# A cross-attention and mixture FFN kernel: tile 3 normalised ahead of batch 1's context scaling, a router product and the context flip moved later

### What does this kernel compute?

```python
# x, ctx: (4, 512, 512) float32
xq = quant_dequant_act_1x128(_layernorm(x))   # fp8 e4m3 grid, one scale per row and 128 columns
cq = quant_dequant_weight_128x128(ctx)        # one scale per 128x128 block
x = x + einsum('emk,enk->emn', xq, cq)
xt = _layernorm(x).reshape(2048, 512)
probs = softmax(xt @ w_router)                # 128 experts
topk_p, topk_idx = top_k(probs, 4)
topk_w = topk_p / (sum(topk_p) + EPS)
basis = silu((xt @ w_gate).reshape(T, 8, 256)) * (xt @ w_up).reshape(T, 8, 256)
p = amplitudes[..., 0]**2 + amplitudes[..., 1]**2
mix = p / (sum(p, -1) + EPS)
mixed = einsum('tek,tki->tei', mix[topk_idx], basis)
out = einsum('teh,te->th', mixed @ w_down, topk_w * expert_scale[topk_idx])
out = out + silu(xt @ s_gate) * (xt @ s_up) @ s_down
return x + out
```

### What was edited?

In tile 2 ScalarE does norm2(3) before it scales the context of batch 1, VectorE does z_lo(3) before it masks context tiles 4 and 5, and SyncE issues the transposes of tile 3's z before those of context tiles 4 and 5. The router product of tile 2 moves from the third expert pair of tile 1 to the fourth. The flip of the context maxima moves from the shared pair of tile 2 to the start of its first expert pair, and their spread one group later. VectorE finishes tile 0 ahead of all four context maxima.

```diff
 # SyncE
+                if t == 2:
+                    turn_z(3)
                 for c in early:
                     turn_ctx(c)
-                if 2 <= t + 1 < TILES:
+                if 2 <= t + 1 < TILES and t != 2:
                     turn_z(t + 1)
                 for c in late:
                     turn_ctx(c)
 # ScalarE
                 if t == 2:
+                    norm2(3)
                     for c in range(NB, 2 * NB):
                         scale_ctx(c)
                 if t == 1:
                     split_w(10)
                 abs_shared(t)
-                if front:
+                if front and t != 2:
                     norm2(t + 1)
 # TensorE
                 if t == 2:
                     shared[3] = lambda: down(0)
-                    shared[6] = lambda: [attend(u, 0), flip_ctx(1)]
                 if front:
                     shared.setdefault(6, lambda: attend(u, 0))
                     shared[7] = lambda: attend(u, 1)
...
                 if t == 2:
-                    zero[4] = lambda: spread_ctx(1)
+                    zero[0] = lambda: [coefs(2), flip_ctx(1)]
+                    zero[5] = lambda: spread_ctx(1)
...
                 third = {}
-                second = {6: lambda: route(u)} if front else {}
+                second = {6: lambda: route(u)} if front and t > 1 else {}
+                if t == 1:
+                    third[1] = lambda: route(2)
 # VectorE
                 combine(t, 0)
...
+                if t == 2:
+                    z_lo(3)
                 for c in early:
                     mask_ctx(c)
                 if t > 1:
                     scale_out()
                     finish(s)
-                if front:
+                if front and t != 2:
                     z_lo(u)
...
                 if t == 1:
+                    scale_out()
+                    finish(0)
                     for c in range(NB, 2 * NB):
-                        if c == NB + 1:
-                            scale_out()
-                            finish(0)
                         max_ctx(c)
```

### Where does the old version spend its time?

How to read it: one execution, slowest core, us unless ns; L and a number is a source line. 1 busy time by engine, 2 the same in 40 slices (tenths; PEclk the granted TensorE clock), 3 DMA queues, 4 the chain that set the end, 5 groups by cost and what they waited for, 6 DMA issues and landing times.

```text
span 576.5 us, 7855 instructions
## 1 busy us (share of the span) xinstructions
PE 534.0 (93%) x2576; PEld 254.6 (44%) x2576; DVE 395.6 (69%) x1123; ACT 235.6 (41%) x345; POOL 204.2 (35%) x236
## 2 busy tenths in 40 slices
PE   0349999989899999999999999999999999999997
PEld 0124444444344444444444444444444444444445
DVE  6977899898875777768474777776674747463322
ACT  4687886437134242323433342423334333423210
POOL 2541152625713135635414134735314141311111
PEclk9999999999899999999999999999999999999999
DMA  8724431022313213222123121224121311111110
GB/s 301 264 92 146 156 120 28 19 49 62 65 29 95 71 38 92 55 52 47 40 59 106 29 51 42 56 55 56 41 51 28 58 35 28 47 27 38 28 38 18
DMA packets 68184, 39.05 MB, mean 68 GB/s; under 512 B 55216, under 2 KB 55984, under 8 KB 68144
## 3 DMA queue, kind: packets, MB, share of 16 engines
q1 hardware_dynamic: 68144, 38.56, 25.6%
HBM read 21.24 MB, written 4.19 MB: 44 GB/s over the span
## 4 chain that ended last, share of the span: by engine, by line
PE 72%; DVE 8%; issue 3%; POOL 3%; ACT 1%; DMA 0%; SPq 0%; DVEq 0%; POOLq 0%; ACTq 0%
PE up L1029 28%; PE gate L1029 28%; PE even L1059 9%; DVE x L1302 2%; PE odd L1011 2%; DVE gate_up L1519 1%; PE odd L951 1%; PE even L951 1%; DVE part L1394 1%; POOL hid L601 1%; DVE down_lo L1519 1%; POOL rstd L569 1%; ACT down_hi L675 0%; POOL ctx_in L557 0%; DVE hid L1386 0%
## 5 line engine op out<-in xcount | busy, mean ns | idle before, releaser
L1029 PE MATMUL gate<-gate_up,zT_hi 128*128 128x512 f16 x592 | 176.7, 380 | 0.0
L1029 PE MATMUL up<-gate_up,zT_hi 128*128 128x512 f16 x592 | 176.6, 380 | 0.0
L744 ACT ACTIVATE silu<-gate,w_back 128x512 f32<-128x512 f32 x74 | 50.6, 686 | 185.4 <-PE gate L1029 184.8
L1029 PE MATMUL up<-gate_up,zT_lo 128*128 128x512 f16 x296 | 112.7, 381 | 0.0
L1029 PE MATMUL gate<-gate_up,zT_lo 128*128 128x512 f16 x296 | 112.4, 380 | 0.0
L1029 PEld LDWEIGHTS gate<-gate_up,zT_hi 128*128 128x128 f16 x592 | 58.1, 100 | 66.3 <-issue 1.1
L1394 DVE SCALAR_TENSOR_TENSOR part<-up,coef,silu 128x256 f32<-128x256 f32 x126 | 55.0, 478 | 44.3 <-PE up L1029 39.6
L1029 PEld LDWEIGHTS up<-gate_up,zT_hi 128*128 128x128 f16 x592 | 57.1, 98 | 63.3 <-issue 0.3
L604 POOL TENSOR_TENSOR hid<-hid,part 128x256 f32<-128x256 f32 x47 | 34.6, 736 | 134.7 <-DVE part L1394 134.7
L588 POOL TENSOR_TENSOR gain<-var,minus_half 128x1 f32<-128x1 f32 x16 | 9.2, 577 | 132.8 <-DVE neg_mean L1316 132.8
L1029 PEld LDWEIGHTS gate<-gate_up,zT_lo 128*128 128x128 f16 x296 | 29.0, 98 | 35.3 <-issue 0.6
(11 more groups left out here) (211 smaller groups left out, 814.6 us busy)
## 6 DMA issues: line engine op xcount, KB each, us to landing
ctx_in<-in_ctx SPq DMA_DIRECT2D x16, 256.0 KB, 4.1
x_in<-in_x SPq DMA_DIRECT2D x16, 256.0 KB, 2.9
out<-y_out SPq DMA_DIRECT2D x15, 256.0 KB, 2.2
stage<-in_L_ffn_w_gate SPq DMA_DIRECT2D x2, 1024.0 KB, 7.6
stage<-in_L_ffn_w_up SPq DMA_DIRECT2D x2, 1024.0 KB, 5.0
stage<-in_L_ffn_shared_w_gate SPq DMA_DIRECT2D x1, 1024.0 KB, 7.8
stage<-in_L_ffn_shared_w_up SPq DMA_DIRECT2D x1, 1024.0 KB, 9.0
ctx_qT<-in_L_ffn_w_up SPq DMA_DIRECT2D x1, 1024.0 KB, 12.2
```

Source lines behind the costliest of these rows:

```text
L744: nc.scalar.activation(silu[:, k % 2, :], gate_ps[k % 2][:], ACT.Silu, scale=w_back[:, n:n + 1] if t else 1.0 / LN_GAIN).then_inc(silu_don ...
L1029: mm = nc.tensor.matmul(ps[:], zT[a][:, t % 2, kc, :], wgu[:, n - 1 + i, w, kc, :], start=(m == 0), stop=(m == 3 * KC - 1))
```

### What were the times without the change?

| What | Value |
|---|---|
| Times of three runs | 577.07, 579.39, 580.02 us |
| Median | 579.39 us |
| Profiled execution | span 576.5 us from first to last instruction |
| TensorE busy | 534.0 us, 93% |
| VectorE busy | 395.6 us, 69% |
| ScalarE busy | 235.6 us, 41% |
| GpSimd busy | 204.2 us, 35% |
| Granted TensorE clock, mean | 0.997 |

### What happened to the run time?

Change in run time: -0.39%.

The changed kernel takes 576.74 us (median of 20 runs) against 579.36 us for the kernel before (20 runs): a ratio of 0.9961, 95% interval 0.9949 to 0.9973, so 2.3 us or 0.4% faster; the two medians lie 2.6 us apart. Two of the 20 executions of the changed kernel, 649.28 and 727.61 us, were in a slower state and are left out of the ratio. Of the other 18, 17 had a mean granted clock of 1.000 and one of 0.997 (578.18 us). The profiled execution has a span of 575.0 us against 576.5 us, mean granted clock 1.000 against 0.997.

A forecast was written before the change was run, and what follows sets the result against it. From tile 1 on TensorE's products fill nearly every microsecond, so only its standing still can be won: 1.4 us from the transposes plus 0.7 us from the clock, in sum 2.1 us, gives 577.3 us, range 573.0 to 580.0.

The forecast's parts named there:

- an earlier transpose of tile 3's z: Ahead of tile 3's router product: two context transposes (2.54 us) leave zT's path, less 1.1 us of delay, winning 1.4 us.
- a clock that might stay up: Behind the wait at tile 3's router product: clock 0.89 for 15 us costs 1.65 us; 0.4 of it counted, 0.7 us.
- the 1.1 to 1.8 assumed: On VectorE in tile 2: finish(1), which the store of tile 1 awaits, now stands behind z_lo, worth 1.1 to 1.8 us.
- a slack of 2 us: Later context rounding has slack of about 2 us and costs nothing in the likeliest case.
- VectorE's serial steps up to tile 3's statistics: VectorE works without a gap around the two short waits, and these steps don't move; no value given.
- The short waits: TensorE's 1.3 us waits for tile 2's route and the context maxima go, but return at down or attention products; no value.
- The feared slower case: Context scaled only after norm2 and z_lo: attend(4,0) waits 3 us, the clock falls again, 1.65 us; about 582.5 us.
- the best case: Full gain of 3.9 + 1.65 us at tile 3's route and one of the short waits: 572.5 us.

### Why was the prediction right on the size and wrong on where it comes from?

The forecast was 577.3 us, 2.1 us faster, and the kernel came to 576.7 us, 2.6 us faster by the medians. The sum was 1.4 us from an earlier transpose of tile 3's z plus 0.7 us from a clock that might stay up. The clock gave nearly all of it and the earlier transpose about 0.1 us, so that the sum came near is luck.

**The main cause is the clock.** In the kernel before, TensorE stands still for 3.9 us ahead of the router product of tile 3, and the granted clock in the second and third of the 3 us stretches from 144 to 153 us is 0.68 and 0.75, a mix of the 1.2 and 2.4 GHz levels. In the changed kernel it stands still for 2.1 us and the clock stays at 1.00. Filling the wait of the kernel before with 14 products that nobody reads, without starting anything useful earlier, gave 576.64 us, the time of the changed kernel (576.65). And the executions of the kernel before that had a mean clock of 1.000 took 576.74 us at the median: at equal clock the change is worth about 0.1 us. The Trainium skill, "TensorE: Matmul & The Clock Gate", section "HAM oscillation — how this bites in real kernels", says that a wait of TensorE can throttle it, so that the next work starts cold. This case agrees that the clock falls with a wait, but in the kernel before not from the first product on: the router product starts at 146.96, the pair of up products at 147.62 still took 0.61 us, the next pair at 148.46 took 1.06, and from 151.90 on a pair took 0.59 again.

**The weight given to the clock was the step that failed.** The prediction read the fall rightly from the profile and priced it at 1.65 us (the trace shows 1.7), but held that a wait near 3 us would be left and so counted only 0.4 of it. Its own sum left 3.9 - 1.4 = 2.5 us. The wait left was 2.1 us, and the clock stayed at 1.000 in 28 of 29 executions (17 of 18 and, timed again, 11 of 11). It also took the profiled execution for the usual one. That one had a mean clock of 0.997, while 32 of 52 executions had 0.994 and took 579.9 us. As filling the one wait brought every execution to 1.000, both amounts follow from that wait. That is why the medians differ by 2.6 to 2.9 us where the spans of the two profiled executions differ by 1.5.

**The earlier transpose came near its size, by two misses that cancel.** 1.4 us were expected: 2.5 us of context transposes out of its path, less 1.1 us by which VectorE's finish of tile 1, and with it the store of tile 1, would come later. Measured from the start of the down_lo split of tile 1, ahead of which the change moves nothing on VectorE, the z transpose was issued 1.1 us earlier, as the store came 1.5 us later. Of these 1.5, z_lo ahead of the masks cost 0.6 us (with only the z steps moved, the finish ended 0.6 us later), less than the 1.1 to 1.8 assumed. The other 0.9 us is the early finish of tile 0, told below, which had no term. The likely reason that z_lo cost so little is that in the old order two VectorE instructions of this stretch fell beside GpSimd's context rounding. Of these, out_scale for tile 1 ended only with it (kernel before):

```profile
137.81 1.34 POOL L563 TENSOR_TENSOR ctx_q<-ctx_in,ctx_m 128x512 bf16<-128x512 f32 x1
137.94 1.23 DVE L1426 TENSOR_TENSOR out_scale<-hid_unscale,w_back 128x1 f32<-128x1 f32 x1
```

In the changed kernel it took 0.15 us, and z_lo, the other, 0.68 us instead of 1.78. No run separates the two.

**Starting the router product earlier was taken to be a gain at the end, and almost none of it arrives.** In the changed kernel it starts 1.1 us earlier, measured as above, but tile 4's first attention product follows 12.2 us behind it, where it is 11.1 us in the kernel before with its wait filled. With only the z steps moved it starts 2.0 us earlier, and 0.9 us of that arrives. That attention product now waits for x_qT, the transposed input of tile 4, which nothing in the change brings forward. SyncE's issue of it, before and changed, and the wait on TensorE in the changed kernel:

```profile
154.72 1.19 SPq L463 DMA_TRANSPOSE x_qT<-x_q  x1
```

```profile
155.82 1.19 SPq L463 DMA_TRANSPOSE x_qT<-x_q  x1
...
158.27 0.39 PE L954 MATMUL even<-ctx_qT,x_qT 128*128 128x512 bf16 x1 [0.90 <-DMA x_qT<-x_q]
```

The prediction gave context rounding, which runs ahead of x_q on GpSimd, a slack of 2 us, and that held for what it was asked: with only the z steps moved, the last rounding ended 1.6 us later and x_qT was issued as early as before. In the changed kernel it is issued 0.85 us later from the common start, which is the work of the early finish of tile 0.

**The early finish of tile 0 is a cost of 0.9 us that the prediction missed.** It held that VectorE's serial steps up to tile 3's statistics do not move. Finishing tile 0 ahead of all four context maxima put a tiny multiplication of one element per partition beside a GpSimd addition: 0.69 us instead of 0.15, and 0.47 us of wait behind it. With it put back, tile 4's first attention product came 0.86 us earlier. The Trainium skill, "SBUF — State Buffer", section "Who interferes with whom", says that a VectorE instruction with two inputs in SBUF contends with a GpSimd instruction that reads SBUF, and that a reduction never does. The trace agrees: the reduction in the same place kept its 0.67 us. The 0.47 us behind it is not explained; behind the 1.23 us of the kernel before the next instruction followed after 0.10 us.

**The short waits were judged rightly.** The two waits of 1.3 us were given no value. With the TensorE moves and the early finish of tile 0 alone the kernel took 579.49 us, as before (but 1.6 us more than the kernel before at the same mean clock of 0.997), and waits came back at the down products, 0.8 us each, one for the down_lo split and one for the attention sum, both of VectorE. With the z steps alone the kernel took 575.93 us, the whole gain or a little more.

The feared slower case, 3 us of wait at tile 4's first attention product and a second fall of the clock, did not come. It was priced at 582.5 us, outside the stated range, as the best case of 572.5 us was. A wait of nearly that size came elsewhere, when the store was also moved behind the z transposes: TensorE then waited 2.8 us for VectorE at an up product, the clock was 0.66 and 0.77 in the 3 us stretches from 150 us on, and the kernel took 577.69 us. The stage is held by VectorE's serial work as well, so removing the wait ahead of the router product only moves it.

### What carries over to other kernels?

In this kernel a wait of the busy TensorE cost its length plus what the clock lost behind it, and shortening it paid through the clock even where nearly all the time won was waited for again later. Look at the granted clock behind each long wait and over many executions, not only the profiled one, and test the clock's part by filling the wait with products that nobody reads. Before counting an earlier start as won, look at what its next consumer waits for. Before moving a small VectorE instruction, see what GpSimd runs at its new place.

### What did the hardware show that was not expected?

- The mean clock of whole executions takes a few steps, and the same kernel falls on different ones: 1.000, 0.997 and 0.994, with medians of 576.74, 577.86 and 579.94 us for the kernel before.
- Between 60 and 200 us, waits on TensorE of 3.9, 4.1 and 2.8 us were followed by a fall in the traces, waits of 2.1 and 1.8 us by none. With the finish of tile 0 put back in its old place the profiled execution waits 2.1 us as well and keeps its clock, but 7 of that kernel's 10 executions lost some. What decides it there is open, as those executions have no trace.
- One multiplication of 128x1 took 0.69 us beside a GpSimd addition in the changed kernel and 1.23 us beside a longer GpSimd instruction in the kernel before, where the median of its line is 0.15 us. Both ended within 0.03 us of the GpSimd instruction beside them.
